# O of the graph two further moved in front of Q, with its banks and GpSimd's order changed

## What was changed

- TensorE: O of graph m + 2 is made before Q of graph m, right after t. All four blocks of nodes are begun with the first half of t's features (chunk 0), and then finished with the second half; so four banks are open at once: 4 and 5 as before, and 2 and 3 (the second half of V's). The waits are laid accordingly.
- VectorE: the two additions that make r of graph m + 2 (add_input), and the split of x1t of graph m + 1, come before the four steps of u. The aggregate and the variance of the first pair of graph m, which stood after the second step of u, come after the fourth; then come the first statistics of graph m + 2, and the first shift.
- GpSimd: rstd1 of graph m + 1 is taken before the split of adj's blocks 1, 2 and 3 (it stood behind 1 and 2); rstd2 of the second pair of graph m - 1 stands behind block 1 (it stood ahead of block 3). The rest of its order (x1b, rstd2 of the first pair of graph m, x_l, adj_l of block 0 of graph m + 3) is unchanged.

```diff
--- before.py
+++ after.py
@@ -202,6 +202,17 @@
         def by_node(tile, c):
             return tile[:, c, :].rearrange("p (k g j) -> p k g j", g=GROUPS, k=BLOCKS)
 
+        def o_pair(m, half):
+
+            if m > 1 and half == 1:
+                return psum[:, V_BANK[2]:V_BANK[2] + 2, 0:FEATURES]
+            if m > 1:
+                return psum[:, O_BANK[0]:O_BANK[0] + 2, 0:FEATURES]
+            return psum[:, O_BANK[half], :].rearrange("p (k f) -> p k f", k=2)
+
+        def o_place(m, k):
+            return o_pair(m, k // 2)[:, k % 2, :]
+
         def sums(m):
 
             return r if is_last(m) else u
@@ -457,26 +468,46 @@
                     last = add_to_t(m, f, k)
                 last.then_inc(t_mm, 1)
 
-            def make_o(m):
+            def make_first_o(m):
                 for f in range(CHUNKS):
                     reach(pe, th_out, m, 2, f + 1)
                     reach(pe, tl_out, m, 2, f + 1)
-
-                reach(pe, exp_out, m - 2, 4, 4)
-                for half in range(2):
-                    for k in range(2):
-                        rows = slice((2 * half + k) * P, (2 * half + k + 1) * P)
-                        for n, (st, mv, c) in enumerate(low_last(t_h, t_l, w0_h, w0_l)):
-                            last = nc.tensor.matmul(psum[:, O_BANK[half], k * FEATURES:(k + 1) * FEATURES],
-                                                    st[:, c, rows], mv[:, c, :],
-                                                    start=(n == 0), stop=(n == 3 * CHUNKS - 1))
-                    last.then_inc(o_mm, 1)
+                for k in range(BLOCKS):
+                    rows = slice(k * P, (k + 1) * P)
+                    for n, (st, mv, c) in enumerate(low_last(t_h, t_l, w0_h, w0_l)):
+                        last = nc.tensor.matmul(o_place(m, k), st[:, c, rows], mv[:, c, :],
+                                                start=(n == 0), stop=(n == 3 * CHUNKS - 1))
+                    if k % 2:
+                        last.then_inc(o_mm, 1)
+
+            def make_o(m):
+
+                for c in range(CHUNKS):
+                    reach(pe, th_out, m, 2, c + 1)
+                    reach(pe, tl_out, m, 2, c + 1)
+                    if c == 0:
+
+                        reach(pe, exp_out, m - 2, 4, 4)
+                    for k in range(BLOCKS):
+                        if c == 0 and k == 2:
+
+                            reach(pe, vh_out, m - 2, 2, 2)
+                            reach(pe, vl_out, m - 2, 2, 2)
+                        rows = slice(k * P, (k + 1) * P)
+                        for n, (st, mv) in enumerate(passes(t_h, t_l, w0_h, w0_l)):
+                            last = nc.tensor.matmul(o_place(m, k), st[:, c, rows], mv[:, c, :],
+                                                    start=(c + n == 0), stop=(c == CHUNKS - 1 and n == 2))
+                        if c == CHUNKS - 1 and k % 2:
+                            last.then_inc(o_mm, 1)
 
             def make_attention(m, queries, keys=range(BLOCKS)):
                 if queries[0] == 0:
                     reach(pe, vh_out, m, 2, 2)
 
                     reach(pe, vl_out, m, 2, 2)
+                if exists(m + 2) and queries[0] == 2:
+
+                    reach(pe, r_out, m + 2, 2, 2)
                 for k in keys:
                     if queries[0] == 0:
                         reach(pe, wgth_out, m, 4, k + 1)
@@ -558,6 +589,11 @@
                     make_x1t(m + 1, 0)
                     make_x1t(m + 1, 1)
                     fold_biases()
+                if exists(m + 2):
+                    if exists(m):
+                        make_o(m + 2)
+                    else:
+                        make_first_o(m + 2)
                 if is_last(m):
                     make_last_attention(m)
                 elif is_last(m + 1):
@@ -568,9 +604,6 @@
                 elif exists(m):
                     for q in range(BLOCKS):
                         make_attention(m, (q,))
-                if exists(m + 2):
-                    make_o(m + 2)
-
             each_turn(turn)
 
         @block.scalar
@@ -780,9 +813,7 @@
             def add_input(m, half):
                 blocks = slice(2 * half, 2 * half + 2)
                 reach(dve, o_mm, m, 2, half + 1)
-                nc.vector.scalar_tensor_tensor(r[:, blocks, :].rearrange("p k f -> p (k f)"),
-                                               psum[:, O_BANK[half], :], 0.0,
-                                               xin[:, m % 2, blocks, :].rearrange("p k f -> p (k f)"),
+                nc.vector.scalar_tensor_tensor(r[:, blocks, :], o_pair(m, half), 0.0, xin[:, m % 2, blocks, :],
                                                ALU.max, ALU.add).then_inc(r_out, 1)
 
             def first_statistics(m):
@@ -945,6 +976,11 @@
                     dve.wait_ge(wvh_out, 1)
                     nc.vector.tensor_tensor(wv_l[:, :, 0:FEATURES], wv_f[:, :, :], as32(wv_h[:, :, 0:FEATURES]),
                                             ALU.subtract).then_inc(wvl_out, 1)
+                if later:
+                    add_input(m + 2, 0)
+                    add_input(m + 2, 1)
+                if is_moved(m + 1) and now:
+                    split_x1t(m + 1)
                 if is_last(m):
                     sum_statistics(m, (0,))
                     invert_sums(m, (1,))
@@ -957,16 +993,12 @@
                         invert_sums(m, (q,))
                         add_attention(m, (q,))
                         sum_statistics(m, (q,))
-                        if q == 1:
-                            aggregate(m, 0)
-                            find_variance(m, 0)
-                        if q == 2 and is_moved(m + 1):
-                            split_x1t(m + 1)
+                    aggregate(m, 0)
+                    find_variance(m, 0)
+                if later:
+                    first_statistics(m + 2)
+                if now and not is_last(m):
                     find_shift(m, 0)
-                if later:
-                    add_input(m + 2, 0)
-                    add_input(m + 2, 1)
-                    first_statistics(m + 2)
                 if is_last(m):
                     aggregate(m, 0)
                     find_variance(m, 0)
@@ -1035,14 +1067,14 @@
 
             def turn(m):
                 split = exists(m) and exists(m + 2)
-                if split:
-                    split_adj(m + 2, (1, 2))
                 if exists(m + 1):
                     find_first_deviation(m + 1)
+                if split:
+                    split_adj(m + 2, (1,))
                 if exists(m - 1) and not is_last(m - 1):
                     find_deviation(m - 1, 1)
                 if split:
-                    split_adj(m + 2, (3,))
+                    split_adj(m + 2, (2, 3))
                 if exists(m + 1):
                     add_bias(m + 1)
                 if exists(m) and not is_last(m):
```

## The program it belongs to

```python
t = einsum('bnm,bmf->bnf', a, x)                     # "t"
out = relu(einsum('bnf,fd->bnd', t, kernel)) * mask  # "O"
x = layernorm(x + out)                               # "r", then x1
query, keyt, value = x @ Wq.T + bq, x @ Wk.T + bk, x @ Wv.T + bv   # "y" (q and k folded), "V"
weight = adj * exp(query @ keyt.T)                   # "scores", wgt
weight = weight / sum(weight, axis=2)
x = layernorm(x + weight @ value)                    # "Q", then u and the output
```

## The kernel as it stood

| what | value |
|---|---|
| time, median of 3 runs | 425.79 us (424.85 to 426.12) |
| profiled execution, its own time | 425.17 us |
| its span in the profile | 423.3 us |
| TensorE busy (matmul) | 413.6 us, 98% |
| VectorE busy | 342.0 us, 81% |
| ScalarE busy | 286.8 us, 68% |
| GpSimd busy | 207.3 us, 49% |
| y of turn 0 begins | 28.0 us (its first L351 product at 29.4, less 1.4) |
| y of turn 8 begins | 231.98 us |
| y of turn 14 begins | 382.19 us |
| granted TensorE clock | 1.00 from 30 to 400 us |

### Its profile

The page is one execution under the profiler, slowest core; times in us unless marked ns, Lnnn a source line. Parts: engine busy times, 40 slices in busy tenths (PEclk is TensorE's granted clock), DMA queues, the critical chain, the costliest instruction groups (busy, mean ns, idle before and its releaser), DMA issues.

```text
span 423.3 us, 7579 instructions
## 1 busy us (share of the span) xinstructions
PE 413.6 (98%) x2576; PEld 372.0 (88%) x2576; DVE 342.0 (81%) x870; ACT 286.8 (68%) x597; POOL 207.3 (49%) x290
## 2 busy tenths in 40 slices
PE   8999999999999999999999999999999999999994
PEld 6898988989889798988989899898988989898994
DVE  4886869978697796978969698898888888788886
ACT  4685467875668767677776667878576786845582
POOL 3265383643926357383554837364482736531301
PEclk9999999999999999999999999999999999999999
DMA  7910614426163261815416173452517234130102
GB/s 258 326 51 11 189 51 143 156 64 186 50 178 121 76 181 45 227 72 148 153 58 192 51 185 115 134 161 67 187 50 198 103 120 130 51 101 0 51 0 101
DMA packets 32982, 50.17 MB, mean 119 GB/s; under 512 B 2864, under 2 KB 18480, under 8 KB 32944
## 3 DMA queue, kind: packets, MB, share of 16 engines
q1 hardware_dynamic: 32368, 49.17, 37.5%
q10 hardware_dynamic: 576, 0.52, 0.4%
HBM read 33.95 MB, written 15.73 MB: 117 GB/s over the span
## 4 chain that ended last, share of the span: by engine, by line
PE 40%; POOL 16%; ACT 13%; DMA 13%; DVE 8%; issue 5%; SPq 3%; DVEq 0%; POOLq 0%
PE psum L486 10%; PE psum L393 9%; PE psum L417 8%; POOL adj_l L994 8%; DMA x1t_f<-turned 7%; POOL x_l L987 5%; DMA turned<-x1s 5%; PE psum L470 5%; ACT x L624 4%; PE psum L379 4%; ACT x_abs L599 3%; SPq L275 3%; PE psum L347 3%; ACT x1t_h L633 2%; POOL rstd L1015 2%
## 5 line engine op out<-in xcount | busy, mean ns | idle before, releaser
L1033 POOL TENSOR_TENSOR x1b<-x,bv 128x256 f32<-128x256 f32 x64 | 45.1, 735 | 113.7 <-DVE wgt_l L888 111.9
L994 POOL TENSOR_TENSOR adj_l<-adj,adj_h 128x256 fp32r<-128x256 f32 x112 | 79.4, 743 | 0.0
L486 PE MATMUL psum<-v_h,wgt_h 128*128 128x258 f32 x240 | 68.2, 284 | 0.7 <-DVE wgt_l L888 0.6
L486 PE MATMUL psum<-v_l,wgt_h 128*128 128x258 f32 x240 | 67.7, 282 | 0.0
L486 PE MATMUL psum<-v_h,wgt_l 128*128 128x258 f32 x240 | 67.7, 282 | 0.0
L987 POOL TENSOR_TENSOR x_l<-xin,x_h 128x256 fp32r<-128x256 f32 x56 | 39.7, 741 | 38.4 <-ACT x_h L586 36.8
L624 ACT ACTIVATE x<-r,shift,mrstd 128x256 f32<-128x256 f32 x60 | 32.8, 593 | 28.5 <-DVE shift L816 28.5
L633 ACT ACTIVATE x1t_h<-x1t_f 128x512 fp32r<-128x512 f32 x28 | 16.2, 624 | 47.7 <-DMA x1t_f<-turned 47.7
L486 PEld LDWEIGHTS psum<-v_h,wgt_h 128*128 128x128 f32 x240 | 45.5, 190 | 2.2 <-issue 1.6
L417 PE MATMUL psum<-adj_h,x_h 128*128 128x512 f32 x120 | 46.7, 393 | 0.7 <-POOL x_l L1019 0.3
L393 PE MATMUL psum<-x1t_h,y_h 128*128 128x512 f32 x120 | 47.0, 392 | 0.2
(11 more groups left out here) (121 smaller groups left out, 1140.8 us busy)
## 6 DMA issues: line engine op xcount, KB each, us to landing
adj<-in_adj_t SPq DMA_DIRECT2D x64, 256.0 KB, 4.7
xin<-in_x SPq DMA_DIRECT2D x15, 512.0 KB, 3.3
out<-yout SPq DMA_DIRECT2D x15, 512.0 KB, 5.3
turned<-x1s SPq DMA_DIRECT2D x14, 512.0 KB, 2.9
x1t_f<-turned SPq DMA_DIRECT2D x56, 128.0 KB, 3.3
xin<-in_x ACTq DMA_DIRECT2D x4, 128.0 KB, 5.8
wq_f<-in_wq_bq SPq DMA_DIRECT2D x1, 258.0 KB, 5.8
wgt<-in_w SPq DMA_DIRECT2D x1, 256.0 KB, 4.9
```

The costliest lines, as they stand in the source:

```text
L486: last = nc.tensor.matmul(psum[:, q_bank(m)[q], 0:VCOLS], st[:, k, q * P:(q + 1) * P], mv[:, k, :], start=(k == 0 and n == 0), stop=(k == ...
L994: last = nc.gpsimd.tensor_tensor(adj_l[:, k, cols], adj[:, m % RING, k, cols], as32(adj_h[:, k, cols]), ALU.subtract)
L1033: last = nc.gpsimd.tensor_tensor(x1b[:, m % 2, k, :], x1[:, k, :], bv[:, :], ALU.add)
```

## Measured

New time over old: 1.069, so slower.

| | before | after |
|---|---|---|
| time, median | 426.12 us (5 runs, 424.85 to 432.29) | 455.77 us (5 runs, 453.92 to 457.75) |
| ratio to before | 1 | 1.069, 95% interval 1.064 to 1.075 |
| profiled execution, its own time | 425.17 us | 456.1 us |
| its span | 423.3 us | 454.3 us |
| y of turn 0 begins | 28.0 us | 28.1 us |

The change costs 30 us. All of it arises between the y of turn 0 and that of turn 14: 384.6 us instead of 354.0. Turn 0 takes 25.4 us (28.13 to 53.57), the other thirteen (412.71 - 53.57) / 13 = 27.6 us each. Start and tail are the same. The starts of y are those of the timeline; the chain of waits, whose pieces end by modelled ends, puts the kernel before's y of turn 14 at 382.19 and that of turn 8 at 231.98 instead of 231.82.

What follows compares the result with a forecast made beforehand. TensorE was taken to bound the kernel before; the change closes a slower ring of about 26.1 us. Turn 0 at 25.2 plus thirteen turns make 364.5 against 354.2 us, 10.3 more: 436 us, range 429 to 441.

Steps and rivals of the forecast that it cites:

- TensorE bounds the kernel before, at 24.98 us a turn; at most 4.5 us to win: Later turns are all matmuls, 24.98 us from O to O, against 25.5 in the first eight; perfect schedule saves about 4.5.
- the older ring through x1's way over DRAM: First eight turns: GpSimd, x1 over DRAM and ScalarE's x_h, slower than TensorE; shortened by moving 2.8 us of adj_l behind rstd1.
- A new ring through the late variance, GpSimd and O: Q's end, u, variance, power, x_l, adj_l, rstd1, x1, exponentials, wgt_l, t_l, O, Q: 25.94 us, about 26.1 with hops.
- the 1.1 that were forecast: TensorE would stand idle about 1.1 us a turn before O.
- The ring takes 26.1 us: One round from Q's end to the next: 25.94 us of summed terms, about 26.1 us with hops between engines.
- From the power of the first pair to x1: GpSimd's power, then x_l, two adj_l instructions and rstd1 up to x1; the part after the power was 5.74 us.
- From Q's end to that power: A step of u, aggregate and variance after TensorE's last Q; with the power itself 2.45 us.
- O was taken at its old 2.72 us: TensorE's O, standing before Q in the ring, counted at 2.72 us.
- x1 to the last wgt_l: From x1's start through the exponentials to the end of the last wgt_l: 8.64 us.
- Q with 5.74: TensorE's Q, the last term of the ring, counted at 5.74 us.
- Thirteen turns of it, and turn 0 free: Turn 0, without u of an earlier graph, takes 25.2 us; thirteen turns of 26.1 give 339.3; start and tail change little.
- The rival, that the ring has overlap and TensorE's 24.98 us hold: rstd1 early enough, t_l ready when t ends, all turns 24.98 us: about 421.5 us; faster by over 0.3% had chance 0.12.

## Review

### Why the prediction was right in its mechanism and wrong in its size

The forecast was 436 us, in a range of 429 to 441; measured were 455.8 us. Slower was right, the amount was a third of the true one.

**The cause of the loss.** TensorE, which made a turn in 25.3 us on average and in 24.97 where it didn't wait, is put into a ring that takes 27.6 us. VectorE takes the variance of graph m's first pair only after the fourth step of u, so after Q, and Q now ends the turn, as O stands before it. GpSimd raises this variance to its power and, working in order, begins x_l, adj_l and the power rstd1 of the next graph only behind it; x1, the exponentials, wgt_l, t_l, O and Q follow from rstd1. The variance put back by itself took 455.77 to 430.17 us; the power moved behind x_l and adj_l on GpSimd, with the variance left late, took it to 436.2 us. With O left behind Q, and VectorE's split of x1t and additions at their old places, the late variance gave 425.2 us where 420.9 were measured without it, so 4.3 us. With O ahead of Q and the variance early the kernel stood at 430.2, 9.3 us over the same 420.9; an estimated 6 of these are the 0.46 us by which its turns are longer where nothing else waits, 0.40 of it O's longer time right behind t. So neither O's place nor the variance's alone is the 30 us, but the ring that both close, for the most part through GpSimd's order: moving the power there brought back 19.6 of the 25.6 us that the early variance brings, and the other 6 stay open.

**TensorE bounds the kernel before, at 24.98 us a turn; at most 4.5 us to win: right.** With GpSimd's new order alone every turn took 24.97 us and the kernel 420.9 us, 5.2 us less than before by the medians and 4.4 by the profiled executions (425.17 and 420.76). It was also right that this order shortens the older ring through x1's way over DRAM.

**A new ring through the late variance, GpSimd and O: right.** The chain of waits of the changed kernel goes that way from the power to wgt_l, and the timelines show the rest, through t_l, O, Q and the fourth step of u. TensorE stands 1.2 us before O, near the 1.1 that were forecast, but that is luck: the ring leaves it idle for about twice as long, and the other part, 0.9 us a turn on average, it stands before the scores, for y_l, which the prediction didn't have.

**The ring takes 26.1 us: too small, and this step failed.** Measured were 27.6 us. Three terms were mis-sized:
- From the power of the first pair to x1 the sum had 6.45 us (0.71 and 5.74); the changed kernel took 7.32 (249.39 to 256.71). The 5.74 were read in the kernel before, where VectorE's two small instructions behind rstd1 (mrstd, shift) take 0.16 us each by their medians. With adj_l's block 1 on GpSimd right behind rstd1 their medians are 0.58 and 0.66 us. The new order of GpSimd was in the diff; what stands beside those two instructions had changed, and their price with it.
- From Q's end to that power the sum had 1.74 us and a hop. It took 2.83 (218.93 to 221.76). The split of x1t, which waits for DRAM, had been moved ahead of the four steps of u, so these didn't end with Q but ran behind the split, 0.9 us late in that turn. This differs by turn: in four of twelve turns the fourth step came right after Q and the power 1.95 us after Q's end, near the forecast; in the others it came after 2.3 to 3.4, on average over all twelve 2.4, so 0.4 us more. The turns behind the first sort took 27.2 to 27.4 us, the slowest 28.6, and the mean, 27.6, stands by the same 0.4 us above the fastest. The prediction had the wait for DRAM at nothing. With the split back between the third and the fourth step the kernel took 462.7 us, as its own 1.2 us then lay on the ring in every turn; no run took the wait for DRAM out alone.
- O was taken at its old 2.72 us; in its new place and order it took 2.90 (210.29 to 213.19).

The sum closes: 26.1, 0.9 from the power to x1 and 0.2 for O make 27.2, the fastest turns, and the 0.4 from Q's end to the power make 27.6. The terms that were read right are x1 to the last wgt_l, 8.64 us in both kernels (256.71 to 265.35), and Q with 5.74 (213.19 to 218.93).

**Thirteen turns of it, and turn 0 free: right.** Turn 0 took 25.4 us (25.2 were forecast; it has no late variance, but O's longer time), and nothing moved at the start or at the end. Thirteen times the missing 1.5 us are the 20 us between forecast and measurement. In a ring an error of 5% of one round (26.1 for 27.6) is not thinned by the slack of TensorE: above TensorE's 24.98 us each tenth of a microsecond counts thirteen times.

**The rival, that the ring has overlap and TensorE's 24.98 us hold: wrong for the change, and right for one part of it,** GpSimd's order, which reached just that.

### What to carry to other kernels

When an operation on a side engine is moved later, ask what stands behind it in that engine's own program: here a power of 0.7 us held three operations that the next turn needed at once, and moved behind two of them it gave back 19.6 us. Sum the whole ring before a reorder, and take a margin of several per cent on it where it comes out above the bound of the main engine, for each error is paid in every turn; and read small instructions of VectorE again with the neighbours they will have on GpSimd. Test the parts of a compound change one by one: here one part alone was 1% faster than the kernel before.

### What the runs showed of the hardware

Two instructions of VectorE on 4 elements a partition (mrstd and shift, scalar_tensor_tensor) have medians of 0.16 us in the kernel before and of 0.58 and 0.66 us in the changed one. In one turn of the changed kernel they start at 227.75 and 228.37, while GpSimd's adj_l of 128x256 runs from 227.57 to 229.0, and with GpSimd's new order alone the medians are 0.41 and 0.18, between the two. The variance of the next graph (tensor_scalar, 4 elements, one tensor input) shows it too: 0.51 us beside x_l in the changed kernel, 0.16 with the first pair's variance put back, where it mostly runs with GpSimd idle. That the overlap is the cause is read from the traces; no run took it alone.

The Trainium skill, GPSIMD Engine Reference, section Specifications, states that GpSimd's SBUF interfaces are shared with VectorE, with contention for VectorE's instructions in a 2-port mode or with two SBUF inputs. The trace agrees in kind for mrstd and shift, which have two SBUF inputs, with the numbers above; whether the variance runs in such a mode no run here shows.

O's 24 products follow each other by 0.118 us in one turn of the changed kernel (22 steps from 210.48 to 213.07), where four banks are begun and then finished, against 2.72 us for 24, so 0.113, in the kernel before, which finishes one block after the other. The order of the banks alone doesn't set this: in turn 1 of the changed kernel, for one, the second half of O, over the same four banks, goes at 0.113 us as well. What does is open.
